# Writing out TensorE's program for the first 376 steps of a recurrent LSTM

## The diff under test

The loop begins later. TensorE's program now has the cells 0 to 374 and the gates 1 to 375 written out, with waits on growing constants; the loop of eight steps runs 14 times, and the last cell stays. The work of a step and the programs of ScalarE and GpSimd stay as they are; VectorE's waits on s_u have other constants, as the first subtraction comes at step 374 and no longer at step 6.

```diff
+STRAIGHT = 376
...
                     if tt == 0:
-                        pe.wait_ge(s_xr, (1 if gone else 2) + k % 2)
-                    prepare(k + 1, tt, (2 if gone else 3) if t % RING == GROUP else 0)
+                        pe.wait_ge(s_xr, 1 + k % 2 if gone else 2 + k)
+                    prepare(k + 1, tt, 0 if tt else 2 if gone and t % RING == GROUP else 2 + k if t == STRAIGHT - GROUP else 0)
...
                 gates(0, 0, 0)
-                for t in range(RING - 1):
-                    end = RING - 1 if t == RING - 2 else 0
+                for t in range(STRAIGHT - 1):
+                    end = STRAIGHT - 1 if t == STRAIGHT - 2 else 0
                     cell(t, 0, end)
                     gates(t + 1, 0, end)
-                with pe.Fori(1, LOOPS):
+                with pe.Fori(STRAIGHT // RING, LOOPS):
                     for t in range(RING - 1, 2 * RING - 1):
                         end = RING if t == 2 * RING - 2 else 0
                         cell(t, RING - 1, end)
...
-                        dve.wait_ge(s_u, t + 1 if t < RING - 1 else (t + 1) % RING + 1)
+                        dve.wait_ge(s_u, t + 1 if t < STRAIGHT - 1 else (t + 1) % RING + 1)
```

## The program it belongs to

```python
def step(carry, x_t):
    h, c = carry
    sel_in = jnp.concatenate([h, c, x_t], axis=-1)
    logits = sel_in @ W_sel.T + b_sel
    onehot = one_hot(argmax(logits, axis=-1), 4)
    g_all = einsum('bi,sgi->bsg', x_t, W_ih) + einsum('bh,sgh->bsg', h, W_hh) + b_ih + b_hh
    g = einsum('bsg,bs->bg', g_all, onehot)
    i, f, g, o = split(g, 4)
    c2 = sigmoid(f) * c + sigmoid(i) * tanh(g)
    h2 = sigmoid(o) * tanh(c2)
    return (h2, c2), h2
```

## Baseline

| | |
|---|---|
| time, median of 3 | 1504.98 us (1504.72 to 1515.31) |
| profiled execution, slowest core | 1501.0 us |
| cores, from the fastest to the slowest | 1471.7 to 1501.0 us |
| TensorE matmuls, busy | 1442.5 us (96%), 44369 records |
| TensorE weight loads, busy | 1151.1 us (77%), 44370 records |
| VectorE busy | 635.6 us (42%) |
| ScalarE busy | 711.1 us (47%) |
| instruction queues, moved | 0.46 and 0.52 MB |
| cell of step 0 starts | 359.96 us |

### Its profile

How to read it: one execution, slowest core, us unless ns; L and a number is a source line. 1 busy time by engine, 2 the same in 40 slices (tenths; PEclk the granted TensorE clock), 3 DMA queues, 4 the chain that set the end, 5 groups by cost and what they waited for, 6 DMA issues and landing times.

```text
span 1501.0 us, 97664 instructions; the slowest of 8 cores (1471.7 to 1501.0 us)
## 1 busy us (share of the span) xinstructions
PE 1442.5 (96%) x44369; PEld 1151.1 (77%) x44370; DVE 635.6 (42%) x2784; ACT 711.1 (47%) x3750; POOL 116.7 (8%) x467
## 2 busy tenths in 40 slices
PE   7963999989999999999999999999999999999999
PEld 3341566656888888888888888888888888888888
DVE  1243545752344444444444444444444444444443
ACT  2233345773444444444444444444444444444444
POOL 1022111210000000000000000000000000000000
PEclk9966556997999999999999999999999999999999
DMA  9206321400000000000000000000000000000000
GB/s 214 87 1 150 95 28 29 57 2 2 3 2 0 2 0 2 0 2 0 2 0 2 0 2 0 2 0 2 0 2 0 2 0 2 0 2 0 2 0 3
DMA packets 15447, 26.47 MB, mean 18 GB/s; under 512 B 2444, under 2 KB 10780, under 8 KB 15100
## 3 DMA queue, kind: packets, MB, share of 16 engines
q1 hardware_dynamic: 15356, 25.50, 7.8%
HBM read 19.39 MB, written 6.09 MB: 17 GB/s over the span
## 4 chain that ended last, share of the span: by engine, by line
PE 75%; issue 1%; DVE 0%; ACT 0%; POOL 0%; POOLq 0%; DVEq 0%
PE g_ig L937 14%; PE g_lf L937 12%; PE g_lf L960 8%; PE cr L970 8%; PE g_o L944 7%; PE g_o L965 7%; PE g_lf L955 6%; PE g_lf L950 4%; PE g_ig L902 4%; PE g_lf L902 2%; PE g_o L909 2%; PE g_o L895 0%; PE g_ig L895 0%; PE fill L890 0%; PE g_lf L895 0%
## 5 line engine op out<-in xcount | busy, mean ns | idle before, releaser
L937 PE MATMUL g_ig<-wh,hs 128*16 128x128 f32 (+3 forms) x7920 | 309.4, 273 | 0.4 <-issue 0.2
L1090 DVE TENSOR_SCALAR sel<-kc,behind 128x8 f32<-128x8 f32 x495 | 114.3, 231 | 422.9 <-ACT over L1062 422.9
L1062 ACT ACTIVATE over<-g_lf 128x4 f32<-128x4 f32 x495 | 86.2, 174 | 348.2 <-PE g_lf L937 348.2
L937 PE MATMUL g_lf<-wh,hs 128*16 128x68 f32 (+3 forms) x7920 | 215.2, 226 | 0.4 <-DVE hs L1109 0.3
L944 PE MATMUL g_o<-wh,hs 128*16 128x128 f32 (+3 forms) x3960 | 199.7, 273 | 0.0
L937 PEld LDWEIGHTS g_ig<-wh,hs 128*16 128x16 f32 (+3 forms) x7920 | 197.6, 100 | 1.4 <-issue 1.3
L1073 ACT ACTIVATE tc<-g_lf 128x4 f32<-128x4 f32 x496 | 86.0, 173 | 205.8 <-PE g_lf L955 205.8
L960 PEld LDWEIGHTS g_lf<-sel,vv 128*64 128x64 f32 x1980 | 105.2, 134 | 79.3 <-DVE sel L1090 28.3
L1066 ACT ACTIVATE tig<-g_ig 128x128 f32<-128x128 f32 x496 | 137.7, 278 | 36.8 <-PE fill L991 6.0
L970 PE MATMUL cr<-c,sel 128*24 128x64 f32 (+3 forms) x3960 | 152.9, 226 | 0.0
L1109 DVE SCALAR_TENSOR_TENSOR hs<-g_o,tc 128x4 f32<-128x4 f32 x496 | 80.5, 162 | 170.1 <-ACT tc L1073 167.5
(11 more groups left out here) (140 smaller groups left out, 2053.5 us busy)
## 6 DMA issues: line engine op xcount, KB each, us to landing
X<-x_dram SPq DMA_DIRECT2D x31, 250.0 KB, 11.8
q_stack<-q_scratch SPq DMA_DIRECT2D x24, 124.0 KB
k_stack<-k_scratch SPq DMA_DIRECT2D x24, 124.0 KB
v_scratch<-vt SPq DMA_DIRECT2D x4, 496.0 KB
vx<-v_scratch SPq DMA_DIRECT2D x4, 496.0 KB
q_scratch<-parts SPq DMA_DIRECT2D x4, 372.0 KB
k_scratch<-parts SPq DMA_DIRECT2D x4, 372.0 KB
wx<-w_ih_dram SPq DMA_DIRECT2D x1, 1040.0 KB
```

Source lines behind the costliest of these rows:

```text
L937: made.append(nc.tensor.matmul(bank[32 * s:32 * s + m, 0:n], hs[:, at:at + m], wh[:, s, half, cols], start=False, stop=True, skip_group_ch ...
L1090: nc.vector.tensor_scalar(sel[tt][:, ROW * nxt:ROW * (nxt + 1)], const(K_PICK)[:, ROW * tt:ROW * (tt + 1)], behind[:, 0:1], 0.5, ALU.is_gt ...
```

## Measured

The kernel now needs 6.6% more time.

| | before | after |
|---|---|---|
| time, median | 1510.14 us (1504.72 to 1515.63, 4 runs) | 1610.3 us (1596.06 to 1616.98, 4 runs) |
| ratio | 1 | 1.0659, 95% interval 1.0516 to 1.0802 |
| profiled execution, slowest core | 1501.0 us | 1615.2 us |
| TensorE matmuls, busy | 1442.5 us (96%) | 1504.7 us (93%) |
| queue q8 (instructions) | 28 packets, 0.46 MB | 274 packets, 4.49 MB |

The change makes the kernel slower by 6.6%. Its lines stand one further down: L937 of before is L938 of after.)

The account below looks back on a forecast made before the run. TensorE, busy nearly all the time, was taken to bound the kernel. 1505 us plus 368 more fresh steps at 0.185 us (68 us) gave 1573 us; the prediction was 1568 us, range 1525 to 1605.

Parts of the forecast that it names:

- The change removes a cost of about zero: At the LSTM loop's jump back: it costs nothing that can be seen, so removing it saves about zero.
- TensorE sets the step, so what fresh code costs is on the path.: In the LSTM steps: TensorE computes 18.17 of 18.50 us, so all the extra cost of fresh steps lengthens the kernel.
- A fresh step costs 0.185 us more.: TensorE steps run for the first time: 2.485 us against 2.300 us; 368 more such steps add 68 us.
- only half of them are from fetching: TensorE's early holes: partly from the start of the stage; with half from fetching, the sum is 1539 us.
- if streaming falls behind further than in these first steps, it is above 1600: Instruction fetching in the written-out steps: if it lags more than in the first steps, the time exceeds 1600 us.
- A fetch that runs steadily stays ahead: Rival: early holes belong to the stage's start, fetching keeps ahead of 2.3 us a step; 1504 us; within 1%: chance 0.12.

## Looking back

### Why the prediction was right in its direction and too small

**The cause, shown.** When TensorE runs code of an LSTM step that is not yet in the engine, the step takes 0.275 us longer. In the changed kernel 360 steps that had run from a loop of eight steps took 924.90 us and before 825.90 us on the slowest cores, with the same 30608 matmul records (914.9 to 926.2 us and 825.8 to 826.7 us over all eight cores); these 99.0 us are the change of the time (1610.3 - 1510.1 = 100 us). What separates the two is code that comes by the instruction queue: 246 packets of 16 KB more. While a loop of eight steps runs after its first pass, this queue moves nothing. With the loop's body copied 46 times into the program and its waits left as they were, the same steps took 924.60 us and the kernel 1607.58 us. With 192 steps written out and not 376 it took 1547.0 us, where the kernel before took 1504.0. With a loop of 16 steps, hardly any of it written out, the queue moved 387 packets and the kernel took 1825.06 us. So what was good about the loop is that its body of eight steps stays in the engine: neither the waits nor the loop as such explain the times.

The Trainium skill (Runtime: NRT & Kernel Launch, section Instruction fetch mechanics) says that TensorE's instruction memory holds 128 KiB, 2048 instructions, and is filled in blocks of 16 KiB, 256 instructions. The runs agree: packets have 16 KB; an estimate with its 256 instructions, at 246 packets for 368 steps, gives a step 171 instructions (the trace has 170 matmul and weight load records a step), so eight steps are some 1370, which stayed, and sixteen are some 2740, which did not.

**"The change removes a cost of about zero", as the loop's jump back shows no idle time.** Right. A jump back to code that is in the engine could not be seen, and the last 112 steps, looped in both kernels, take 256.40 us on the slowest core of both.

**"TensorE sets the step, so what fresh code costs is on the path."** Right. In the kernel before TensorE had 1.3 us of idle time in the 825.90 us, so there was no slack to take up a stall, and the 360 steps grew by 99.0 us where the kernel grew by 100.

**"A fresh step costs 0.185 us more."** This is the step that failed, and with it the range: the forecast was 1568 us, up to 1605, and 1610.3 was measured (two of its four runs, 1596.06 and 1604.26 us, lie below 1605). The mechanism was right and the term too small: it measured 0.275 us on the slowest core (99.0 / 360) and 0.27 in the median of the eight. With 0.275 the same sum is 1505 + 368 x 0.275 = 1606 us.

The 0.185 was the mean of the first 15 steps, the only fresh ones of the kernel before, and the first three of them cost nothing extra. Windows of that kernel, steps 0 to 3 and 3 to 15:

```profile
360.60:367.40 6.80, 6.80 (x260) 5.86 (x260) 2.90 (x16) 3.36 (x21) 0.21 (x1) 1.00 0.02 5
367.40:397.90 30.50, 29.01 (x1032) 24.15 (x1028) 11.64 (x61) 13.42 (x84) 1.50 (x7) 1.00 0.02 5
```

Steps 1 to 3 take 6.80 us with no idle time, as three steps of the loop do. Steps 4 to 15 take 30.50 / 12 = 2.54 us, which is 0.25 us more than the 2.294 us of the loop; from these twelve alone the sum would have been 1505 + 368 x 0.25 = 1597 us. On the eight cores of before, steps 4 to 15 take 2.54 to 2.61 us, 0.25 to 0.31 us more than in the loop, so the 0.275 us measured over 360 steps was there already. In the changed kernel the first three steps are as cheap, 6.81 us on each of the eight cores (with 42 more instructions ahead of the stage, 6.81 to 7.31), but steps 13 to 15 took 7.53 to 8.18 us. Windows of the changed kernel, steps 0 to 3 and 12 to 15:

```profile
373.80:380.60 6.80, 6.80 (x261) 5.87 (x260) 2.89 (x16) 3.36 (x21) 0.21 (x1) 1.00 0.02 5
403.80:411.80 8.00, 7.20 (x257) 5.93 (x252) 2.86 (x15) 3.36 (x21) 0.00 (x0) 1.00 0.02 4
```

By the estimate above, twelve steps are 2052 instructions, four more than eight blocks, so in both groups of three the blocks begin at nearly the same places, and the places do not explain the cheap start. The prediction had allowed for the opposite ("only half of them are from fetching") and, in half a sentence, for what came ("if streaming falls behind further than in these first steps, it is above 1600"). Why the first three steps go free was not tested.

Behind them a new block costs 0.41 us in the mean, and more or less with the instruction of the step on which it falls. These places drift slowly: in the changed kernel steps 24 to 84 took 2.64 us and steps 150 to 230 took 2.51 us, and with 42 more instructions ahead of the stage 2.50 and 2.65 us.

**"A fetch that runs steadily stays ahead", the way to no loss at all.** It did not hide the cost, yet it is no lack of bandwidth: by the profile q8's 274 packets took 1.2% of 16 engines' 1615.2 us, or 1.1 us each, and one is needed every 925 / 240 = 3.9 us. The trace shows when TensorE stops. In these 360 steps its eight cores have 856 holes of over 0.15 us with no releaser; 842 of them end 1.2 to 1.6 us after the last packet of q8 has landed, where one in ten would by chance. So the holes go with the arrival of a block. Whether TensorE waits until it can use the block, or is held up by taking it in, is open.

The same section of the Trainium skill (Runtime: NRT & Kernel Launch, Instruction fetch mechanics) calls the crossing of a block "mostly hidden". Here TensorE starts one of its 170 matmuls and weight loads of a step every 13 ns or so and has no slack; the measurement decides, and the crossing is not hidden.

### What to carry to other kernels

Before you write out a loop, look at what the loop costs (idle time at the jump; here none) and at what the first pass costs against the later ones: in the kernel before, that was already 2.49 against 2.29 us a step. Here a loop on the saturated engine was worth keeping while its body stayed in the engine (1510 us), and one whose body was too long was the worst of all (1825 us, against 1610 with most of it written out). When you take a cost from the first passes of something, look whether it is there from the very first one: here three of fifteen steps went free, and the mean over all of them was too low. And measure it over enough steps, as the cost of a block of code also depends on where in the step it begins.

### What the runs showed that had not been expected

- A jump back to code that has left the engine stops TensorE for 3.04 us, and the granted clock then falls to 0.50 for more than 8 us; with a body of 16 steps the kernel is 21% slower. The Trainium skill (Runtime: NRT & Kernel Launch, section Instruction fetch mechanics) says that a taken branch whose target is not in the current window of two pages has to fetch the target's page first. For the loop of 16 steps the trace agrees, with 3.04 us. It differs on the two pages: the loop of eight steps is more than five such pages long by the estimate above, and its jump back cost nothing that could be seen. The section also says that kernels prefer full unrolling where possible; here writing out 376 steps cost 6.6%, as the body of eight steps stays in the engine.
- The holes can be followed by a lower clock now and then. In the changed kernel a stretch of 3.4 us behind some of them has the granted clock at 0.50; in the kernel before, none of the eight cores leaves 1.00 in the same 360 steps.

```profile
581.00:584.30 3.30, 2.31 (x88) 1.93 (x80) 0.80 (x5) 0.86 (x7) 0.16 (x1) 1.00 0.02 5
584.30:587.70 3.40, 3.40 (x88) 2.89 (x84) 1.13 (x7) 1.15 (x8) 0.00 (x0) 0.50 0.02 5
```

  TensorE had been busy for 2.31 of the 3.30 us before it fell. On this core it is the only such stretch in the 360 steps, so that it takes at most 1.7 us of the 99.0. The lowest mean clock of a core over these steps is 0.989.
